# Softmax by compact reciprocals: dividing the probabilities, and exponentials that read PSUM head by head

## The chip, the core and the metric

The kernel runs on one core of one Trainium2 chip. The metric is the device time of one execution in microseconds. The engines in the text are TensorE (PE; its weight loads are PEld), VectorE (DVE), ScalarE (ACT), GpSimd (POOL) and the DMA queues of SyncE (SP).

## The reference, cut to what matters

32 sequences of 93 tokens (16 image patches, 77 text tokens) of width 192 pass one transformer block; all data is fp32. Two attentions stand in a row, and both end in a softmax:

```python
# outer attention, 12 heads of 64, causal
scores = einsum('bqhe,bkhe->bhqk', q, k) / sqrt(64)
pattern = softmax(where(causal, scores, -inf), axis=-1)
z = einsum('bhqk,bkhe->bqhe', pattern, v);  h = h + z @ W_O + b_O
...
# inner attention of the feed-forward block, 12 heads of 16, not causal
att = softmax(einsum('bhqd,bhkd->bhqk', q, k) * 16 ** -0.5, axis=-1)
o = einsum('bhqk,bhkd->bhqd', att, v);  x = x + o @ proj_w + proj_b
...
# then layernorm, gate, top 2 of 8 experts, gelu MLPs, weighted sum
```

Before the block stand an image projection and a text embedding; after the attentions stand the experts.

## The kernel before, in words

Text and image features are built first (to about 120 us), then the attentions run, then the experts (from about 1000 us). Only the attentions are touched.

**Bodies.** The attentions work on groups of 4 sequences, 8 groups, and are pipelined over "bodies" n = 0 to 9: body n does the outer attention of group n (part a), the inner attention of group n-1 (part b) and the routing of group n-2 (part c). Body 0 has a alone, body 1 has a and b, bodies 2 to 7 have all, body 8 has b and c, body 9 has c. Bodies 3 to 6 are a hardware loop (`attn_bodies`, L438). Every engine has its own instruction list; order between engines is by semaphores alone, and each engine takes its list in order.

**Fronts.** A body begins with its projections q, k, v of both attentions (`front_of`, L150), dense products on PE.

**Units and steps.** Then come up to 12 units, a0, b0, a1, b1 and so on (`units_of`, L130). A unit holds 8 heads: two score banks of 4 heads, 96 queries by 93 keys each (`s_bank[j]`). The work of a unit is spread over steps, by lags (`LAG_T`, `LAG_PV`, `LAG_PROJ`, L115). At step s PE does, in this order: the scores of unit s (`scores`, L1402; 8 products L1412 for an a unit, 2 wide ones L1421 for a b unit), the product with v of unit s-3 (L1493 to L1508), the transposes of unit s-2 (L1516), and after most units a projection of unit s-4 (`posts_of`, L136): wo after an a unit (12 products, L1530), pj after a b unit (6, L1533), and twice a body the turns of the next group's n.

**The softmax of a unit before.** An a unit: DVE adds the causal mask while it moves the scores out of PSUM (L1168). A b unit: ACT copies them out (L916). Then for both: DVE takes the maximum of each row (L1172), POOL subtracts it (`shift`, L736, L741), ACT takes the exponential (L921), PE transposes (L1516), ACT copies the transposed e into `eT` (L927). PE multiplies `eT` by v into `z_bank[0]` (L1498, L1506) and, with as many products again, by a block of ones into `z_bank[1]` (L1500, L1508): the second bank then holds each row's sum, repeated over all partitions of its head. DVE takes the reciprocal of the whole second bank (L1180, 128 by 384 for an a unit, 128 by 192 for a b unit) and multiplies the first by it into `z1T` or `z2T` (L1182). PE's next product waits until both banks are read (L1492).

**What else stands in these lists.** POOL scatters rows to the experts, one indirect DMA at each of the first eight steps of bodies 2 to 9 (`scatter`, L744, L751), and adds residual rows (L760). DVE does the routing of part c before the units (`route`, L1091), the normalisation of the next group at step 3 (L1161, L1046), and the sums after each projection (L1189, L1196).

## Time and profile before

| | us |
|---|---|
| median of 3 runs | 1344.57 (1343.88 to 1348.25) |
| the profiled execution | 1343.67 |
| its span | 1341.7 |
| busy in it: PE, PEld | 1096.3, 960.9 |
| busy in it: DVE, ACT, POOL | 841.7, 463.2, 477.1 |
| DVE reciprocals L1180, 96 of them | 187.5 |
| POOL subtractions L741, 192 of them | 150.8 |
| ACT exponentials L921, 192 of them | 91.2 |

A busy time is the sum of an engine's instructions; it says nothing of who waits for whom. The chain that ended last does: it is followed back from the last instruction, at each step to what released it. PE's ends are modelled, since its products are pipelined. The granted clock is the share of TensorE's full speed that was granted in a stretch, between 0.5 (1.2 GHz) and 1 (2.4 GHz).

### The profile page before, as it was taken

The numbers are of one execution on the slowest core, as the hardware profiler recorded it, in microseconds if no ns is written. First come the engines' busy times: TensorE is split into PE (matmuls) and PEld (weight loads), VectorE is DVE, ScalarE is ACT, GpSimd is POOL, SyncE is SP. The second block draws the span as 40 slices with busy tenths as digits, with TensorE's granted clock in tenths as the row PEclk, the third lists the DMA queues.
The fourth block names the chain that finished last, engine by engine and source line by source line (L and its number), as shares of the span: only waits on it lengthen the run. The fifth ranks groups of instructions, "written<-read, shape, count | busy, mean of one in ns | idle before, by whom it ended". The sixth has DMA issues, their size and how long they took to land.

```text
span 1341.7 us, 26871 instructions
## 1 busy us (share of the span) xinstructions
PE 1096.3 (82%) x9349; PEld 960.9 (72%) x9349; DVE 841.7 (63%) x1785; ACT 463.2 (35%) x1003; POOL 477.1 (36%) x488
## 2 busy tenths in 40 slices
PE   2777989889888979889888898896842999999991
PEld 1656877677777769668678777775541889999991
DVE  4386564876786775775875876677661445555554
ACT  1343424434433423433442343441411233333330
POOL 5540204325625523622732552553632112222120
PEclk9877779989799689789689778977665899999996
DMA  8401000000000000000000000000007711111128
GB/s 185 94 26 48 1 1 9 2 9 12 17 10 12 17 5 16 17 4 19 14 6 20 8 12 10 5 15 10 12 19 191 189 40 38 41 41 38 41 73 247
DMA packets 63905, 52.83 MB, mean 39 GB/s; under 512 B 29616, under 2 KB 58341, under 8 KB 63798
## 3 DMA queue, kind: packets, MB, share of 16 engines
q1 hardware_dynamic: 42931, 36.00, 10.7%
q0 software_dynamic: 11024, 12.83, 3.6%
q10 hardware_dynamic: 9842, 2.57, 0.9%
q8 instruction: 68, 1.11, 0.4%
q14 instruction: 40, 0.32, 0.1%
HBM read 32.79 MB, written 18.48 MB: 38 GB/s over the span
## 4 chain that ended last, share of the span: by engine, by line
PE 50%; DVE 22%; issue 12%; DMA 7%; POOL 5%; ACT 1%; ACTq 1%; DVEq 1%; SPq 0%; POOLq 0%
PE bank L1373 10%; PE bank L1562 9%; DVE zinv L1180 9%; PE bank L1574 7%; PE bank L1530 5%; PE bank L1516 3%; PE bank L1498 2%; DMA y_d<-y_row,xt 2%; PE bank L1421 2%; POOL score L741 2%; PE bank L1506 2%; PE bank L1500 2%; DVE smax L1172 2%; POOL xs_d L751 2%; DVE z1T L1182 1%
## 5 line engine op out<-in xcount | busy, mean ns | idle before, releaser
L1180 DVE RECIPROCAL zinv<-bank 128x384 f32<-128x384 f32 (+1 forms) x96 | 187.5, 1954 | 47.3 <-PE bank L1500 27.1
L741 POOL TENSOR_TENSOR score<-score,smax 96x372 f32<-96x372 f32 x192 | 150.8, 806 | 164.3 <-DVE smax L1172 163.4
L1562 PE MATMUL bank<-xT,w_now 96*128 96x128 f32 (+1 forms) x1296 | 157.3, 278 | 3.3 <-DVE w_now L483 1.8
L1562 PEld LDWEIGHTS bank<-xT,w_now 96*128 96x128 f32 (+1 forms) x1296 | 154.7, 194 | 4.4 <-DVE xT L1262 3.9
L927 ACT COPY eT<-bank 93x384 f32<-93x384 f32 x192 | 84.9, 475 | 175.4 <-PE bank L1516 175.4
L802 POOL DMA_INDIRECT y_d<-y_row,xt x54 | 51.9, 961 | 244.3 <-DVE y_row L1285 244.3
L1574 PE MATMUL bank<-w_now,hidT 128*128 128x192 f32 x648 | 118.1, 334 | 0.0
L1172 DVE TENSOR_REDUCE smax<-score 96x4 f32<-96x372 f32 x192 | 93.6, 527 | 37.5 <-ACT score L916 37.5
L1262 DVE TENSOR_SCALAR xT<-bank,g2col,b2col 96x128 f32<-96x128 f32 x108 | 39.1, 402 | 122.0 <-PE bank L1548 122.0
L1516 PE MATMUL bank<-ident,score 96*93 96x96 f32 x768 | 114.8, 309 | 0.2 <-ACT score L921 0.2
L1516 PEld LDWEIGHTS bank<-ident,score 96*93 96x93 f32 x768 | 95.7, 209 | 17.5 <-issue 8.4
L1574 PEld LDWEIGHTS bank<-w_now,hidT 128*128 128x128 f32 x648 | 107.6, 195 | 0.3
L946 ACT ACTIVATE hidT<-bank 128x384 f32<-128x384 f32 x108 | 52.7, 491 | 149.9 <-PE bank L1562 149.9
L921 ACT ACTIVATE score<-score 96x372 f32<-96x372 f32 x192 | 91.2, 516 | 25.1 <-POOL score L741 25.0
L751 POOL DMA_INDIRECT xs_d<-rows,posi x64 | 85.2, 1331 | 28.6 <-issue 17.1
L1498 PE MATMUL bank<-eT,v 93*64 93x96 f32 x768 | 77.9, 287 | 16.6 <-DVE z2T L1182 9.3
L768 POOL TENSOR_TENSOR k2bd<-k2T,head_rows 128x1536 f32<-128x1536 f32 x16 | 43.9, 2747 | 117.8 <-ACT k2T L905 117.8
L1498 PEld LDWEIGHTS bank<-eT,v 93*64 93x64 f32 x768 | 52.7, 162 | 45.6 <-issue 38.1
L1530 PE MATMUL bank<-wo,z1T 128*96 128x192 f32 x384 | 85.1, 382 | 0.1
L1506 PE MATMUL bank<-eT,v 93*32 93x96 f32 x768 | 41.8, 297 | 52.6 <-DVE z1T L1182 49.7
L1530 PEld LDWEIGHTS bank<-wo,z1T 128*96 128x96 f32 x384 | 73.7, 200 | 5.2 <-DVE h_res L1189 0.3
L1500 PE MATMUL bank<-eT,ones_first 93*64 93x96 f32 x768 | 75.9, 281 | 0.0
(237 smaller groups left out, 2228.3 us busy)
## 6 DMA issues: line engine op xcount, KB each, us to landing
experts_w<-in_L_ffn_w SPq DMA_DIRECT2D x16, 576.0 KB
xt<-xs_d SPq DMA_DIRECT2D x54, 97.0 KB, 2.0
r_d<-h_keep SPq DMA_DIRECT2D x8, 279.0 KB
txt_d<-txt_h SPq DMA_DIRECT2D x22, 84.0 KB, 1.7
h_in<-txt_d SPq DMA_DIRECT2D x8, 231.0 KB
last_r<-r_d SPq DMA_DIRECT2D x3, 576.0 KB, 7.7
last_ya<-y_d SPq DMA_DIRECT2D x3, 576.0 KB, 8.3
last_yb<-y_d SPq DMA_DIRECT2D x3, 576.0 KB, 6.9
```

Source lines behind the costliest of these rows:

```text
L741: pool.tensor_tensor(score[:, at, :, 0:S], score[:, at, :, 0:S], smax[:, at].unsqueeze(2).broadcast_to([SL, UH, S]), ALU.subtract).then_in ...
L751: pool.indirect_dma_start(out=xs_d, out_offset=bass.IndirectOffsetOnAxis(ap=posi[0:S, choice, g:g + 1], axis=0), in_=rows[0:S, choice, g, ...
L921: act.activation(score[:, k % 3 * 2 + j, :, 0:S], score[:, k % 3 * 2 + j, :, 0:S], ACT.Exp).then_inc(s["exp_done"], 1)
L1172: dve.tensor_reduce(smax[:, k % 3 * 2 + j], score[:, k % 3 * 2 + j, :, 0:S], AX.X, ALU.max).then_inc(s["smax_done"], 1)
L1180: dve.reciprocal(zinv[:, 0:width], z_bank[1][:, 0:width]).then_inc(s["zinv_done"], 1)
L1373: ins = pe.matmul(to, a.bitcast(F32R), b.bitcast(F32R), start=first and k == 0, stop=last and k == len(products) - 1)
L1498: pe.matmul(z_bank[0][64 * j:64 * j + 64, own], v1[0:S, 2 * half + g, 2 * c + j, :], eT[0:S, k % 2 * 2 + j, own], start=True, stop=True)
L1500: ins = pe.matmul(z_bank[1][64 * j:64 * j + 64, own], ones_first[0:S, 0:64], eT[0:S, k % 2 * 2 + j, own], start=True, stop=True)
L1516: ins = pe.transpose(t_bank[j][0:S, h * SL:(h + 1) * SL], score[:, k % 3 * 2 + j, h, 0:S], ident[0:SL, 0:SL])
L1530: ins = pe.matmul(bank[0:SL, 0:D], z1T[:, g // 2, A_ENTRIES.index((g % 2, c)), :], wo[:, c, :], start=c == 0, stop=c == PAIRS - 1)
L1562: ins = pe.matmul(banks[2 + h][:, j * 128:(j + 1) * 128], w1_now[0:HALF + c, p % 2, c, first:first + 128], xT[0:HALF + c, p % 2, c, :], st ...
L1574: ins = pe.matmul(banks[6 + par][:, 0:D], hidT[:, par, c * 128:(c + 1) * 128], w2_now[:, par, c * D:(c + 1) * D], start=c == 0, stop=c == ...
```

## The change

The softmax is divided earlier. The rows' sums are taken before the transpose, where a row of 93 probabilities lies in one partition, so that a unit has 96 by 8 sums and as many reciprocals; POOL multiplies the probabilities by them (`norm`), and the product with ones and the reciprocal of a bank are gone. `z_bank` holds one unit in each of its two banks, and ACT copies it out.

For a units, DVE sums the rows after the exponential. For b units (the inner attention) q is negated, so that the bank holds minus the scores; DVE takes the minimum straight from PSUM, and ACT takes exp(-x + minimum) from PSUM, one head at a time with the minimum as bias vector, and writes the sum of the row as it goes. Copy and subtraction are gone there. The order on ACT changes too: at step s the exponentials of a unit s-1 stand first, then those of b unit s, then the copy of z of unit s-3, then the copies into `eT` of unit s-2.

```diff
@@ buffers @@
-        smax = sb("smax", [SL, 6, UH])
+        smax, ssum, sinv = (sb(f"s{n}", [SL, 3, 2, UH]) for n in ("max", "sum", "inv"))
-        zinv = sb("zinv", [128, UH * SL])
@@ POOL: shift, body @@
-                if 0 <= k < len(b.units):
+                if 0 <= k < len(b.units) and b.units[k][0] == "a":
...
+            def norm(b, k):
+                if 0 <= k < len(b.units):
+                    pool.wait_ge(s["sinv_done"], b.units_before + k + 1)
+                    for j in range(2):
+                        at = k % 3 * 2 + j
+                        pool.tensor_tensor(score[:, at, :, 0:S], score[:, at, :, 0:S], sinv[:, k % 3, j].unsqueeze(2).broadcast_to([SL, UH, S]),
+                                           ALU.mult).then_inc(s["normed"], 1)
...
                     shift(b, step)
+                    norm(b, step - 1)
                     scatter(b, step)
@@ ACT: body @@
-                        act.mul(q2T[:, k, :], bank[:, 0:GT], DH2 ** -0.5).then_inc(free, 1)
+                        act.mul(q2T[:, k, :], bank[:, 0:GT], -DH2 ** -0.5).then_inc(free, 1)
...
+                    k = step - LAG_T + 1
+                    if 0 <= k < len(b.units) and b.units[k][0] == "a":
+                        for j in range(2):
+                            act.wait_ge(s["shifted"], b.a_units_to(k) * 2 + j + 1)
+                            act.activation(score[:, k % 3 * 2 + j, :, 0:S], score[:, k % 3 * 2 + j, :, 0:S], ACT.Exp).then_inc(s["exp_done"], 1)
                     k = step
                     if 0 <= k < len(b.units) and b.units[k][0] == "b":
                         for j in range(2):
-                            act.wait_ge(s["score_done"], (b.units_before + k) * 2 + j + 1)
+                            act.wait_ge(s["smax_done"], (b.units_before + k) * 2 + j + 1)
                             at_least(act, s["et_done"], (b.units_before + k) * 2 - 5 + j)
-                            act.copy(score[:, k % 3 * 2 + j, :, 0:S], s_bank[j][0:SL, 0:UH * SL].rearrange("p (h t) -> p h t", h=UH)[:, :, 0:S]).then_inc(s["score_out"], 1)
-                    k = step - LAG_T + 1
+                            for h in range(UH):
+                                ins = act.activation(score[:, k % 3 * 2 + j, h, 0:S], s_bank[j][0:SL, h * SL:h * SL + S], ACT.Exp, scale=-1.0,
+                                                     bias=smax[:, k % 3, j, h:h + 1], accum_out=ssum[:, k % 3, j, h:h + 1])
+                            ins.then_inc(s["exp_done"], 1)
+                    k = step - LAG_PV
                     if 0 <= k < len(b.units):
-                        for j in range(2):
-                            act.wait_ge(s["shifted"], (b.units_before + k) * 2 + j + 1)
-                            act.activation(score[:, k % 3 * 2 + j, :, 0:S], score[:, k % 3 * 2 + j, :, 0:S], ACT.Exp).then_inc(s["exp_done"], 1)
+                        kind, half, i = b.units[k]
+                        act.wait_ge(s["pv_done"], b.units_before + k + 1)
+                        dst = z1T[:, half, UH * i:UH * i + UH, :] if kind == "a" else z2T[:, half, 2 * i:2 * i + 2, :]
+                        act.copy(dst.rearrange("p a b -> p (a b)"), z_bank[k % 2][:, 0:(UH if kind == "a" else 2) * SL]).then_inc(s["z_out"], 1)
@@ DVE: body @@
+                        for j in range(2):
...
+                            if b.units[k][0] == "a":
+                                dve.tensor_tensor(score[:, at, :, 0:S], scores, causal[:, :, 0:S], ALU.add).then_inc(s["score_out"], 1)
+                            else:
+                                dve.tensor_reduce(smax[:, k % 3, j], scores, AX.X, ALU.min).then_inc(s["smax_done"], 1)
                         if b.units[k][0] == "a":
...
+                    k = step - LAG_T + 1
                     if 0 <= k < len(b.units):
-                        dve.reciprocal(zinv[:, 0:width], z_bank[1][:, 0:width]).then_inc(s["zinv_done"], 1)
-                        dve.wait_ge(s["zinv_done"], b.units_before + k + 1)
-                        dve.tensor_tensor(dst.rearrange("p a b -> p (a b)"), z_bank[0][:, 0:width], zinv[:, 0:width], ALU.mult).then_inc(s["z_out"], 1)
+                        if b.units[k][0] == "a":
+                            for j in range(2):
+                                dve.wait_ge(s["exp_done"], (b.units_before + k) * 2 + j + 1)
+                                dve.tensor_reduce(ssum[:, k % 3, j], score[:, k % 3 * 2 + j, :, 0:S], AX.X, ALU.add).then_inc(s["sums_done"], 1)
...
+                        dve.reciprocal(sinv[:, k % 3].rearrange("p j h -> p (j h)"), ssum[:, k % 3].rearrange("p j h -> p (j h)")).then_inc(s["sinv_done"], 1)
@@ PE: scores, body @@
-                at_least(pe, s["score_out"], (b.units_before + k) * 2)
+                if k == 0 or b.units[k - 1][0] == "a":
+                    at_least(pe, s["score_out"], b.a_units_to(k) * 2)
+                if k == 0 or b.units[k - 1][0] == "b":
+                    at_least(pe, s["exp_done"], (b.units_before + k) * 2)
...
-                        at_least(pe, s["z_out"], b.units_before + k)
+                        at_least(pe, s["z_out"], b.units_before + k - 1)
...
-                                for j in range(2):
-                                    ins = pe.matmul(z_bank[1][64 * j:64 * j + 64, own], ones_first[0:S, 0:64], eT[0:S, k % 2 * 2 + j, own], start=True, stop=True)
...
-                            pe.wait_ge(s["exp_done"], (b.units_before + k) * 2 + j + 1)
+                            pe.wait_ge(s["normed"], (b.units_before + k) * 2 + j + 1)
```

Two places show what moves. On ACT, within one round (an a unit and a b unit) in the middle of the loop's body, the order was, from the copy of a b unit's first bank on:

```order
L916 COPY score<-bank 96x4x93
L914 REGISTER_ALU
L82 REGISTER_ALU
L916 COPY score<-bank 96x4x93
L920 ISA
L921 ACTIVATE score<-score 96x4x93
L920 REGISTER_ALU
L921 ACTIVATE score<-score 96x4x93
L927 COPY eT<-bank 93x384 x2
L921 ACTIVATE score<-score 96x4x93 x2
L927 COPY eT<-bank 93x384 x2
```

and is now, from the second exponential of the a unit on:

```order
L933 ACTIVATE score<-score 96x4x93
L937 ISA
L82 REGISTER_ALU
L940 ACTIVATE score,ssum<-bank,smax 96x93 x4
L937 REGISTER_ALU
L82 REGISTER_ALU
L940 ACTIVATE score,ssum<-bank,smax 96x93 x4
L948 COPY z1T<-bank 128x384
L954 COPY eT<-bank 93x384 x2
L946 REGISTER_ALU
L948 COPY z2T<-bank 128x192
```

The b unit's bank was read by a copy that stood ahead of everything else in its step; it is now read by eight exponentials that stand behind the a unit's, and the copies of z and `eT` stand behind them.

On DVE, at step 3 of the loop's body, where the next group's h is normalised (L1046 before, L1073 now), the order was:

```order
L1172 TENSOR_REDUCE smax<-score 96x4 x2
L1046 TENSOR_SCALAR n<-h_in,ln_mv,ln_rstd 96x192 x4
L1171 ISA
L1172 TENSOR_REDUCE smax<-score 96x4
L1171 REGISTER_ALU
L1172 TENSOR_REDUCE smax<-score 96x4
L1180 RECIPROCAL zinv<-bank 128x384
L1182 TENSOR_TENSOR z1T<-bank,zinv 128x384
```

and is now:

```order
L1203 TENSOR_REDUCE smax<-score 96x4
L1213 RECIPROCAL sinv<-ssum 96x8
L1073 TENSOR_SCALAR n<-h_in,ln_mv,ln_rstd 96x192 x4
L1193 ISA
L82 REGISTER_ALU
L1199 TENSOR_REDUCE smax<-bank 96x4
L1193 REGISTER_ALU
L82 REGISTER_ALU
L1199 TENSOR_REDUCE smax<-bank 96x4
L1209 TENSOR_REDUCE ssum<-score 96x4 x2
L1213 RECIPROCAL sinv<-ssum 96x8
```

The four normalisations stand ahead of the same unit's row reduction as before, which now reads the bank itself.

## Rows read from the trace of the kernel before

**Rows 1.** The page, part 4: chain that ended last, shares of the span by line.

```profile
PE bank L1373 10%; PE bank L1562 9%; DVE zinv L1180 9%; PE bank L1574 7%; PE bank L1530 5%; PE bank L1516 3%; PE bank L1498 2%; DMA y_d<-y_row,xt 2%; PE bank L1421 2%; POOL score L741 2%; PE bank L1506 2%; PE bank L1500 2%; DVE smax L1172 2%; POOL xs_d L751 2%; DVE z1T L1182 1%
```

**Rows 2.** Windows, unit stages of bodies 1 to 7; columns: us, busy by engine, granted clock, DMA.

```profile
643.89:716.92 73.03, 62.00 (x681) 50.50 (x680) 53.77 (x80) 27.31 (x63) 33.02 (x37) 0.77 0.04 10
...
sum 490.98, PE 406.18 PEld 330.31 DVE 366.71 ACT 189.22 POOL 219.36; mean PE 58.02 PEld 47.19 DVE 52.39 ACT 27.03 POOL 31.34
```

**Rows 3.** Windows, unit stages of body 0 and of body 8.

```profile
148.93:194.91 45.98, 40.06 (x393) 35.85 (x392) 33.46 (x45) 13.08 (x27) 9.44 (x12) 0.70 0.01 1
...
951.65:985.42 33.77, 28.00 (x289) 18.95 (x288) 19.53 (x38) 16.14 (x37) 22.60 (x24) 0.70 0.09 19
```

**Rows 4.** Timeline of body 5, marks of its rounds; columns: start us, us, engine, line, operation.

```profile
643.89 0.92 PE L1412 MATMUL bank<-kT,qT 64*96 64x96 f32 x16
...
646.17 1.00 DVE L1168 TENSOR_TENSOR score<-bank,causal 96x372 f32<-96x372 f32 x2
...
649.10 1.60 PE L1412 MATMUL bank<-kT,qT 64*96 64x96 f32 x16 [0.99 <-ACT score L916]
...
658.27 1.60 PE L1412 MATMUL bank<-kT,qT 64*96 64x96 f32 x16
...
668.92 1.60 PE L1412 MATMUL bank<-kT,qT 64*96 64x96 f32 x16
...
680.92 0.92 PE L1412 MATMUL bank<-kT,qT 64*96 64x96 f32 x16
...
684.06 2.12 PE L1530 MATMUL bank<-wo,z1T 128*96 128x192 f32 x12
...
690.21 0.92 PE L1412 MATMUL bank<-kT,qT 64*96 64x96 f32 x16
...
715.71 1.21 PE L1533 MATMUL bank<-wp,z2T 128*96 128x192 f32 x6 [0.19 <-DVE h_res L1189]
```

**Rows 5.** Timeline of body 5, PE: products, transposes and wo at both clock levels.

```profile
664.64 0.59 PE L1498 MATMUL bank<-eT,v 93*64 93x96 f32 x4
...
667.40 1.59 PE L1516 MATMUL bank<-ident,score 96*93 96x96 f32 x8
...
673.63 3.26 PE L1530 MATMUL bank<-wo,z1T 128*96 128x192 f32 x12
...
686.93 0.39 PE L1498 MATMUL bank<-eT,v 93*64 93x96 f32 x4
...
688.40 0.90 PE L1516 MATMUL bank<-ident,score 96*93 96x96 f32 x8
```

**Rows 6.** Instruction groups by shape, 300 to 1000 us: DVE and POOL; mean ns behind busy.

```profile
L741 POOL TENSOR_TENSOR score<-score,smax 96x372 f32<-96x372 f32 x156 | 122.5, 806 | 113.8 <-DVE smax L1172 112.9
...
L751 POOL DMA_INDIRECT xs_d<-rows,posi x56 | 74.7, 1335 | 10.7 <-issue 10.7
...
L1172 DVE TENSOR_REDUCE smax<-score 96x4 f32<-96x372 f32 x156 | 76.0, 527 | 35.0 <-ACT score L916 35.0
...
L1046 DVE TENSOR_SCALAR n<-h_in,ln_mv,ln_rstd 96x192 f32<-96x192 f32 x20 | 15.9, 851 | 0.0
...
L1046 DVE TENSOR_SCALAR n<-h_res,ln_mv,ln_rstd 96x192 f32<-96x192 f32 x24 | 7.5, 371 | 0.0
```

**Rows 7.** The same view, ACT; the last row is the timeline's, two exponentials in a row.

```profile
L921 ACT ACTIVATE score<-score 96x372 f32<-96x372 f32 x156 | 74.0, 516 | 21.4 <-POOL score L741 21.4
...
L888 ACT ACTIVATE rc_ex<-rc_gap 96x4 f32<-96x4 f32 x8 | 1.6, 204 | 16.7 <-DVE rc_gap L1111 16.7
...
L891 ACT ACTIVATE qT<-bank,bq 128x384 f32<-128x384 f32 x34 | 19.8, 581 | 38.0 <-PE bank L1373 38.0
...
L900 ACT ACTIVATE q2T<-bank 128x384 f32<-128x384 f32 x14 | 6.9, 491 | 32.1 <-PE bank L1466 32.1
...
L927 ACT COPY eT<-bank 93x384 f32<-93x384 f32 x156 | 69.1, 475 | 135.8 <-PE bank L1516 135.8
...
658.75 0.92 ACT L921 ACTIVATE score<-score 96x372 f32<-96x372 f32 x2
```

35 lines of the change are left out of this document (17 added, 18 removed).

## The prediction

> **What bounds the kernel now.** The chain of waits by line [rows 1] is read first: the touched lines are on it (the reciprocal L1180 alone 9%), so the change acts on the path and not beside it. Next come the windows. From its first a-scores to its last projection I call a body's work its unit stage; the seven bodies 1 to 7 spend 490.98 us in it, body 5 for example 73.03 [rows 2], body 0 (a units only) 45.98 and body 8 (b units only) 33.77 [rows 3]. Nothing else in the program is touched, so 570.73 of the 1341.7 us of span can move. The reader is to see in rows 2 that PE is busy 62.0 of 73.03 us at a granted clock of 0.77, and DVE 53.8: PE leads, yet part of its time is waiting and part is half clock.
>
> The timeline of body 5 [rows 4] gives the rounds. A round is one a unit and one b unit; its mark is the start of the a-scores. The six rounds take 5.21, 9.17, 10.65, 12.00 and 9.29 us, and 26.71 from the last mark to the end (715.71 + 1.21). A score matmul of 1.60 us stands at 1.2 GHz, one of 0.92 at 2.4 GHz: rounds 2 to 4 begin at the low level, round 5 at the high one. There the reciprocal hides mostly under the transposes, the projection and the scores.
>
> **The change, part by part.** *PE loses the product with ones.* An a unit's 32 products take 2.76 us at the low level and 1.47 at the high one, start to the next transposes; half of them go, so 1.38 and 0.74 stay [rows 5]. A b unit has half the columns; I take half, 0.69 and 0.37. Transposes take 1.52 (start to the next scores, rows 5 and 4) and 0.90, a wo projection 3.26 and 2.12 [rows 5, 4].
>
> *DVE* loses 96 reciprocals of a whole bank and 96 multiplies, and gains for each a unit two sums, priced as the maxima at 0.53 [rows 6], and for every unit a reciprocal of 8 columns, estimated at 0.2 from the smallest ACT row (0.204, rows 7). A b unit's minimum now reads PSUM; 0.53 too, since the masked add, which reads PSUM, takes 1.00 for two [rows 4].
>
> *POOL* loses 96 subtractions (b units) and gains 192 multiplies of the same shape at 0.81 [rows 6]. In a round with scatters it does six of these and two scatters of 1.34, 7.5 us: under the rounds below, so I price it at nothing, its cover being a round of 8.4 or more.
>
> *ACT* loses the b copy and the wide b exponential; it gains eight exponentials of 93 columns per b unit, which also add up their row, and the copies of z. This is the unknown that decides; call e the time per head. A wide exponential takes 0.516 us, two in a row 0.92, so one more costs 0.40 [rows 7], and 372 columns at (0.516 - 0.204) / 368 = 0.85 ns are 0.316 of it; so 0.09 is fixed, and 93 columns give 0.17. A bias vector adds 0.581 - 0.491 = 0.09 [rows 7]. Reading the sum is in no row. From below it is free: e = 0.26. From above nothing overlaps, and it is one more smallest instruction: 0.204 + 0.079 + 0.09 + 0.20 = 0.57. I take for it what the other optional operand, the bias, adds: **e = 0.35**, eight of them 2.80 us.
>
> **Where the new wait is.** The a-scores of a round are now queued on PE behind the b unit's eight exponentials, since these read the score banks; before, a copy freed them. On ACT these stand behind the a unit's exponentials, and these wait for add, maximum and subtraction. I allow 0.1 for each hand-over between engines (no row gives it alone; 0 or 0.2 moves a round by 0.5). So, in body 5:
>
> Round 1: DVE is busy with routing for 2.28 us after the mark [rows 4], then two adds 1.00, a maximum 0.53, two subtractions 1.61, an exponential 0.52, 2.80, hand-overs 0.3: 9.04.
> Round 2: a-scores 1.60, adds 1.00, maxima 1.05, four normalisations at 0.85 [rows 6], which stand ahead of the b minimum on DVE, minimum 0.53, 2.80, 0.3: 10.68.
> Round 3: 1.60 + 1.00 + 0.53 + 1.61 + 0.52 + 2.80 + 0.4 = 8.46.
> Round 4, where PE's wo projection delays the b-scores: 1.60 + 0.69 + 1.52 + 3.26, first score bank 0.45, minimum 0.53, 2.80, 0.2: 11.05.
> Round 5, high level, counted from the end of the exponentials: a z copy 0.48 and two eT copies 0.85 (0.475 each less an overlap of 0.1, rows 7) hold the next product, 0.2, then 0.37 + 0.90 + 2.12 + 0.46 + 0.53 + 2.80 + 0.1: 8.81.
> From the last mark: 0.92 + 1.00 + 0.53 + 1.61 + 0.52 + 2.80 + 0.3 = 7.68 to the end of the exponentials; copies 1.33 and 0.1; then PE with a b product, transposes, wo and half an n turn at the low level, 0.69 + 1.52 + 3.26 + 0.5; and at the high one 0.74 + 0.90 + 1.21 + 0.37 + 2.12 + 0.5 + 1.21: 22.13.
>
> Sum 70.17 against 73.03. What was a 2.5 us stall on the reciprocal becomes a stall of about 3 us on the exponentials; the gain is that PE has fewer products behind it. Bodies 2 to 6 are taken alike, 350.9; body 1 has no routing (1.26 less, 68.9), body 7 no normalisation and no turns (3.2 less, 66.95): together 486.7, **4.3 less** than 490.98. Body 0 has no exponentials head by head: its first transposes start 7.45 after the mark (two a-scores of 0.92, two pairs of adds of 1.00, a pair of maxima and a pair of sums of 1.05 each, 0.2, a multiply 0.81, hand-overs 0.5), then PE's own work follows, 15.0 at the low level (four transposes, three scores, three products), a wait of 0.7, and 15.1 with three further products, two transposes, two turns, two copies and four projections (the first 2.7, since the clock rises in it): 38.3, **7.7 less**. Body 8 is all exponentials: routing as in round 1 and the first unit, 2.3 + 0.53 + 2.80 + 0.2; four periods of 0.80 (half a b-score at the low level) + 0.53 + 2.80 + 0.3 = 4.43; the last unit 4.33; a tail of copies 1.25, of 0.69 + 1.52 + 1.86 at the low level (a pj projection 1.21, scaled as wo is) and of 0.37 + 0.90 + 0.85 + 0.2 + 0.37 + 1.21 + 1.21 at the high one: 38.3, **4.5 more**. Total -7.5 us on the profiled execution's 1343.67: **1336.2 us**. (That execution stands 0.9 below the median of the runs, 1344.57.) One step of 0.01 in e moves 384 groups of it on the path (48 in each of bodies 1 to 8), 3.8 us; the sum is zero at e = 0.37.
>
> **A rule on the port.** The normalisations of the next group take 0.85 where POOL works beside them and 0.37 where it does not [rows 6]. The Trainium skill, page "SBUF — State Buffer", section "Who interferes with whom", says that VectorE in a two-port mode and GpSimd hold one shared port in turn, each for a whole instruction; these rows agree. By that rule the added multiplies could stand ahead of each normalisation once more, 0.81 x 4 in round 2 of bodies 2 to 6: 16 us.
>
> **The rivals.** *Reading the sum is free* (e = 0.26): 384 x 0.09 = 34.6 less, 1301.6. For it speaks that two exponentials in a row overlap by 0.11; against it, that a bias is paid for. The Trainium skill, page "ScalarE: Activation LUTs", section "What ACT_TABLE_LOAD costs", gives 0.28 us plus 0.833 ns per column with a bias vector and an overlap of 0.093, which makes 0.264 us per head and 1303 us; the bias here, 0.09, agrees with its 0.093, and it names no price for the sum. Chance 0.22.
> *The sum breaks the overlap* (other side): then e = 0.37 + 0.09 = 0.46, 42.2 more, 1378; at the upper end 0.57 it would be 1421. It decides from e = 0.37 on, and every exponential of 48 b units then holds the a-scores longer than the removed stall did. For it: the result must be complete before it is read. Chance 0.24.
> *The clock stays low in round 5*: with fewer products PE does less ahead of the projection. The round then costs what round 4 does, 11.05, and 0.35 more for its b-scores: 2.6 more in seven bodies, 1354. Chance 0.06. The reverse, no fall before the tail's first projection, would give 2.1 x 7 = 15 less, 1321, and is within the forecast.
> *POOL or its port binds*: 16 us as above, 1352. Chance 0.06.
> That the work isn't removed as said is excluded by the order of instructions on each engine, which shows the new rows and no reciprocal of a bank.
>
> **The numbers.** The forecast (e from 0.31 to 0.39, the clock as now or a little better; 1321 to 1352) has 0.42; in it, beyond the 0.3% (4 us) that a measurement of this kernel can tell, 0.28 faster, 0.11 within, 0.03 slower. With the rivals: faster 0.28 + 0.22 = 0.50; same 0.11 + 0.02 + 0.02 = 0.15; slower 0.35. The range runs from 1303, just above the free sum, to 1372, just below the broken overlap, and leaves out about 0.2.
>
> **What would show it.** Right: the exponentials of 93 columns 0.33 to 0.39 apart, PE's a-scores waiting for them in each round, no PE wait for DVE's z, body 8 longer and body 0 shorter by 6 to 9 us, DVE's busy time down by over 150. Wrong: heads under 0.30 or over 0.42 apart; body 8 no longer than before; a-scores waiting for POOL; or the granted clock of the unit stages well off 0.8.

## The result, and the profile after

The changed kernel takes 1311.55 us (median of 4 runs, 1309.19 to 1313.9) against 1346.41 on the same chip before: ratio 0.9735, interval 0.9697 to 0.9773, faster. A second set of runs gave 0.9753 (0.9713 to 0.9793). The profiled execution took 1313.9 us, its span is 1311.8. The forecast was 1336.2 with a range of 1303 to 1372: right in sign, and the time lies in the range, but the gain is 35 us where 7.5 were forecast.

First part 1 of the page of the changed kernel (engine, busy us, share, instructions):

```profile
PE 1056.9 (81%) x7813; PEld 911.1 (69%) x7813; DVE 671.4 (51%) x1785; ACT 544.0 (41%) x1675; POOL 550.8 (42%) x584
```

DVE lost 170 us of busy time, POOL and ACT gained 74 and 81. The windows of the changed kernel, over the unit stages of body 0, body 1, body 5 and body 8, and the sum over bodies 1 to 7 (columns as in rows 2):

```profile
157.67:193.03 35.36, 30.29 (x295) 26.60 (x295) 21.48 (x50) 16.28 (x33) 18.71 (x24) 0.81 0.00 1
224.44:286.72 62.28, 48.53 (x489) 37.75 (x488) 30.99 (x73) 37.34 (x147) 31.48 (x41) 0.86 0.00 1
622.74:692.56 69.82, 55.15 (x489) 42.81 (x488) 32.89 (x80) 37.36 (x147) 42.21 (x49) 0.73 0.04 8
915.20:955.28 40.08, 27.98 (x193) 17.53 (x192) 9.51 (x28) 22.67 (x115) 22.59 (x24) 0.62 0.07 15
...
sum 470.12, PE 373.23 PEld 290.06 DVE 223.69 ACT 260.30 POOL 283.83; mean PE 53.32 PEld 41.44 DVE 31.96 ACT 37.19 POOL 40.55
```

Against [rows 2, 3]: bodies 1 to 7 went from 490.98 to 470.12 (-20.9), body 0 from 45.98 to 35.36 (-10.6), body 8 from 33.77 to 40.08 (+6.3). That makes -25.2. The span moved by -29.9, and the difference is not in the unit stages at all. Between them lie the fronts, which the change does not touch. First the windows of the kernel before, from the last projection of bodies 3, 4 and 5 to the next a-scores, then the same of the changed kernel for bodies 3 and 4:

```profile
498.67:536.97 38.30, 35.14 (x188) 31.91 (x188) 23.28 (x83) 13.30 (x26) 13.76 (x10) 0.91 0.06 17
607.49:643.89 36.40, 33.59 (x189) 30.38 (x189) 23.27 (x83) 13.30 (x26) 13.71 (x10) 0.95 0.07 18
716.92:753.51 36.59, 33.59 (x188) 30.37 (x189) 23.26 (x83) 13.30 (x26) 13.72 (x10) 0.95 0.06 17
```

```profile
487.90:520.43 32.53, 32.04 (x189) 28.83 (x188) 21.76 (x83) 13.28 (x26) 13.66 (x10) 1.00 0.06 18
590.19:622.74 32.55, 32.06 (x188) 28.83 (x189) 21.75 (x83) 13.28 (x26) 13.69 (x10) 1.00 0.06 18
```

38.30, 36.40 and 36.59 became 32.5 each: 13.7 us. These three are the places where the hardware loop goes back; the fronts ahead of bodies 2, 3 and 7, behind no way back, took 32.5 to 32.7 before and after. The rest of the sum is the first stage of the program: body 0 begins at 157.67 us where it began at 148.93. No line of that stage changed, and it is not the kernel: in a second profile of the changed kernel body 0 begins at 153.56, and in those of the other runs below anywhere from 147.75 to 157.62. For that reason the experiments also give the **attention stretch**, from the first a-scores of body 0 to the last projection of body 8: 836.5 us before, 797.6 after (799.3 in a second profile of the changed kernel).

Now the rounds. PE's timeline of the changed kernel, body 5, the marks and the last projection (the columns of rows 4; behind them the idle time and who ended it):

```profile
622.74 0.92 PE L1446 MATMUL bank<-kT,qT 64*96 64x96 f32 x16
...
631.24 1.60 PE L1446 MATMUL bank<-kT,qT 64*96 64x96 f32 x16 [4.28 <-ACT score L940]
...
641.00 1.60 PE L1446 MATMUL bank<-kT,qT 64*96 64x96 f32 x16 [2.12 <-ACT score L940]
...
649.91 1.60 PE L1446 MATMUL bank<-kT,qT 64*96 64x96 f32 x16 [0.47 <-ACT score L940]
...
662.03 0.92 PE L1446 MATMUL bank<-kT,qT 64*96 64x96 f32 x16 [0.85 <-ACT score L940]
...
670.75 0.92 PE L1446 MATMUL bank<-kT,qT 64*96 64x96 f32 x16 [0.85 <-ACT score L940]
...
691.35 1.21 PE L1563 MATMUL bank<-wp,z2T 128*96 128x192 f32 x6 [0.19 <-DVE h_res L1220]
```

The rounds take 8.50, 9.76, 8.91, 12.12, 8.72 and 21.81 (691.35 + 1.21 - 670.75). Each a-score group but the first waits for the exponentials of the b unit, as forecast. What PE waits for in all, before (line of the waiting work, releaser: us, times, longest):

```profile
PE bank L1506 <- DVE z1T L1182: 49.7, 42, 2.5
...
PE bank L1498 <- DVE z2T L1182: 9.3, 8, 1.2
PE bank L1373 <- issue: 9.0, 3, 3.2
...
PE bank L1498 <- DVE z1T L1182: 3.6, 4, 2.5
...
PE bank L1498 <- ACT eT L927: 3.4, 6, 0.9
...
PE bank L1506 <- ACT eT L927: 1.6, 1, 1.6
...
PE bank L1506 <- DVE z2T L1182: 1.3, 2, 1.1
```

and after:

```profile
PE bank L1446 <- ACT score L940: 56.9, 35, 4.3
...
PE bank L1538 <- ACT eT L954: 18.2, 23, 2.1
...
PE bank L1455 <- ACT score L940: 11.5, 5, 4.4
PE bank L1546 <- POOL score L758: 8.9, 13, 2.0
```

64 us of waits for z (49.7 + 9.3 + 3.6 + 1.3) became 68 us of waits for the exponentials (56.9 + 11.5). Beside them the waits for `eT`, whose copies now stand behind the exponentials on ACT, rose from 5.0 us (3.4 + 1.6) to 18.8 (18.2 and 0.6 on L1532). The three waits "issue" ahead of L1373, the first line of the front, are gone; "issue" is time in which the engine waited for nothing that the profile shows. How the exponentials stand on ACT, round 5 of body 5:

```profile
668.06 0.34 ACT L940 ACTIVATE score<-bank,smax 96x93 f32<-96x93 f32 x1 [1.33 <-DVE smax L1199]
668.29 0.19 ACT L940 ACTIVATION_READ_ACCUMULATOR score<-bank,smax 96x1 f32 x1
668.38 0.32 ACT L940 ACTIVATE score<-bank,smax 96x93 f32<-96x93 f32 x1
668.61 0.19 ACT L940 ACTIVATION_READ_ACCUMULATOR score<-bank,smax 96x1 f32 x1
668.70 0.33 ACT L940 ACTIVATE score<-bank,smax 96x93 f32<-96x93 f32 x1
```

Reading the sum is an instruction of its own, of 0.19 to 0.21 us. The heads start 0.31 us apart (639.89 - 638.64 over four in round 2 of the same body is 0.313): e = 0.313.

### The profile page after: what moved, and what is told of

It reads as the page before. It is cut to its first block, busy times and chain, and to the rows that moved or that the text cites. A ratio compares the mean times of both kernels' runs of the same rounds, so it can differ in the third digit from the quotient of the medians.

```text
span 1311.8 us, 24761 instructions
## 1 busy us (share of the span) xinstructions
PE 1056.9 (81%) x7813; PEld 911.1 (69%) x7813; DVE 671.4 (51%) x1785; ACT 544.0 (41%) x1675; POOL 550.8 (42%) x584
## 4 chain that ended last, share of the span: by engine, by line
PE 42%; issue 18%; POOL 14%; DVE 9%; DMA 8%; ACT 6%; ACTq 1%; DVEq 1%; SPq 0%; POOLq 0%
PE bank L1592 9%; PE bank L1604 7%; PE bank L1404 6%; ACT score L940 5%; POOL score L758 5%; PE bank L1560 4%; POOL xs_d L768 3%; POOL score L750 3%; PE bank L1546 3%; DMA r_d<-h_keep 2%; PE bank L1446 2%; DMA y_d<-y_row,xt 2%; PE bank L1455 2%; DVE txt_h L1052 1%; DMA last_yb<-y_d 1%
## 5 line engine op out<-in xcount | busy, mean ns | idle before, releaser
L758 POOL TENSOR_TENSOR score<-score,sinv 96x372 f32<-96x372 f32 x192 | 150.5, 805 | 49.1 <-DVE sinv L1213 48.7
L940 ACT ACTIVATE score<-bank,smax 96x93 f32<-96x93 f32 x384 | 122.1, 332 | 56.6 <-DVE smax L1199 49.8
L1546 PE MATMUL bank<-ident,score 96*93 96x96 f32 x768 | 120.9, 317 | 9.5 <-POOL score L758 8.9
L1546 PEld LDWEIGHTS bank<-ident,score 96*93 96x93 f32 x768 | 100.0, 216 | 30.0 <-issue 16.4
L750 POOL TENSOR_TENSOR score<-score,smax 96x372 f32<-96x372 f32 x96 | 75.3, 803 | 80.8 <-DVE smax L1203 80.8
L1446 PE MATMUL bank<-kT,qT 64*96 64x96 f32 x768 | 59.5, 312 | 59.0 <-ACT score L940 56.9
L1196 DVE TENSOR_TENSOR score<-bank,causal 96x372 f32<-96x372 f32 x96 | 47.7, 537 | 107.8 <-PE bank L1446 107.5
L1446 PEld LDWEIGHTS bank<-kT,qT 64*96 64x96 f32 x768 | 49.8, 212 | 74.3 <-ACT score L940 69.4
L940 ACT ACTIVATION_READ_ACCUMULATOR score<-bank,smax 96x1 f32 x384 | 76.9, 200 | 0.0
L1455 PE MATMUL bank<-k2bd,q2T 64*96 64x384 f32 x192 | 55.8, 666 | 25.7 <-DVE score L1196 14.2
```

The source lines that it names most:

```text
L750: pool.tensor_tensor(score[:, at, :, 0:S], score[:, at, :, 0:S], smax[:, k % 3, j].unsqueeze(2).broadcast_to([SL, UH, S]), ALU.subtract).t ...
L758: pool.tensor_tensor(score[:, at, :, 0:S], score[:, at, :, 0:S], sinv[:, k % 3, j].unsqueeze(2).broadcast_to([SL, UH, S]), ALU.mult).then_ ...
L940: ins = act.activation(score[:, k % 3 * 2 + j, h, 0:S], s_bank[j][0:SL, h * SL:h * SL + S], ACT.Exp, scale=-1.0, bias=smax[:, k % 3, j, h: ...
L1446: ins = pe.matmul(s_bank[j][0:SL, at * SL:(at + 1) * SL], qT[rows_j, c, own], kT[rows_j, c, own], start=True, stop=True)
L1455: pe.matmul(s_bank[j][0:SL, 0:UH * SL], q2T[rows_j, u // 2, (2 * half + g) * SL:(2 * half + g + 1) * SL], k2bd[rows_j, u // 2, :, 2 * half ...
L1546: ins = pe.transpose(t_bank[j][0:S, h * SL:(h + 1) * SL], score[:, k % 3 * 2 + j, h, 0:S], ident[0:SL, 0:SL])
```

## The experiments

Three questions: does the loop's way back explain the 13.7 us outside the units; what did each part of the change bring; and what do the exponentials head by head cost, with and without their sum. The ratios are to the kernel before on the same chip.

### The loop's way back: written out before, in pairs after

```diff
# e1_before_unrolled: the kernel before
-            with eng.Fori(FIRST_FULL + 1, LAST_FULL + 1) as i:
-                body(Body(FIRST_FULL, i))
+            for n in range(FIRST_FULL + 1, LAST_FULL + 1):
+                body(Body(n, n))
# e2_after_pairs: the changed kernel
-            with eng.Fori(FIRST_FULL + 1, LAST_FULL + 1) as i:
-                body(Body(FIRST_FULL, i))
+            with eng.Fori(0, (LAST_FULL - FIRST_FULL) // 2) as i:
+                for d in range(2):
+                    body(Body(FIRST_FULL, i * 2 + (FIRST_FULL + 1 + d)))
```

> The kernel before, with bodies 3 to 6 written out one after the other instead of in a hardware loop; no other change of the work. Theory L (the stall belongs to the loop's way back: PE's list of the next body is not at hand behind the branch): the stretches from the last projection of bodies 3, 4 and 5 to the next a-scores fall from 38.3, 36.4 and 36.6 us to the 32.5 that bodies 1, 2 and 6 show, 13.7 us together, so about 1332.5 us (ratio 0.990). Rival W (something in the work of these fronts is late, a transfer or the routing): the stretches stay as they are and the time is that of before, ratio 1.00.

Measured: 1327.7 us, 0.9857 (0.9807 to 0.9908). The windows between bodies 3 and 4, 4 and 5, 5 and 6:

```profile
507.45:540.14 32.69, 32.05 (x188) 28.83 (x189) 21.47 (x85) 13.30 (x26) 13.97 (x10) 1.00 0.07 18
607.40:640.09 32.69, 32.05 (x189) 28.84 (x189) 22.00 (x85) 13.31 (x26) 13.81 (x10) 1.00 0.07 18
712.23:744.89 32.66, 32.02 (x189) 28.81 (x189) 21.48 (x85) 13.31 (x26) 13.98 (x10) 1.00 0.07 18
```

All three are at 32.7, so theory L holds. Half of the gain of the change, 17.4 us of 35, is to be had from the old kernel without any change of its work; the attention stretch went from 836.5 to 816.3.

> The changed kernel, with the hardware loop over pairs of bodies (3 and 4, then 5 and 6), so that the loop's list on PE is twice as long and it is gone back once; no other change of the work. Theory L (a list that is short enough stays at hand, as in the changed kernel; a long one is fetched anew): the stretch between bodies 4 and 5 rises from 32.5 to 36 to 38 us, those between 3 and 4 and between 5 and 6 stay at 32.5, and the time is 4 to 6 us above the changed kernel's 1311.6, 1315.5 to 1317.5 (ratio to before 0.977). Rival W (the fronts got shorter for a reason in the work): all stretches stay at 32.5, 1311.6 (ratio 0.974).

Measured: 1313.15 us, 0.9766 (0.9719 to 0.9813), with runs from 1303.45 to 1322.52: the time alone says nothing. The trace does. The window between bodies 4 and 5, and what PE waits for in it:

```profile
587.30:622.07 34.77, 32.02 (x189) 28.81 (x189) 21.75 (x83) 13.31 (x26) 13.70 (x10) 1.00 0.07 19
```

```profile
PE bank L1405 <- issue: 2.8, 1, 2.8
```

The same wait of 2.8 us is back, at the one place where the loop now goes back; the stretches between 3 and 4 and between 5 and 6 stay at 32.53. That front grew by 2.2 us and not by the 3.5 to 5.5 expected: before, the fronts behind such a wait also ran at a granted clock of 0.91 to 0.95, here at 1.00. The length of PE's list tells the cases apart. A body of the kernel before issues 681 products and 680 weight loads in its units and 189 and 189 in its front, 1739; the changed one 1355. The instruction queue shows it (packets, MB, share), from 380 us to the start of body 7's units, before:

```profile
q8 instruction: 38, 0.62, 0.6%
```

and after:

```profile
q8 instruction: 7, 0.11, 0.1%
```

Before, a list is fetched anew in each turn of the loop; after, it is not. Written out (e1), the old kernel moves the same 38 packets in this stretch and PE has no such wait: it takes the way back to make the fetch cost time. The Trainium skill, page "Runtime: NRT & Kernel Launch", section "Instruction fetch mechanics", says that a taken branch whose target is not in the engine's current window of instructions forces a fetch before execution goes on; these rows agree, at 2.8 to 3.2 us a time. The same section gives PE 2048 instructions; here a list of 1739 products and loads (other instructions not counted) did not stay, one of 1439 (e11 further down) did.

### The two parts apart

```diff
# e4_compact_only: the changed kernel, ACT and PE (POOL subtracts, DVE takes the maximum and sums for b units too)
-                            act.wait_ge(s["smax_done"], (b.units_before + k) * 2 + j + 1)
+                            act.wait_ge(s["score_done"], (b.units_before + k) * 2 + j + 1)
...
-                            for h in range(UH):
-                                ins = act.activation(score[:, k % 3 * 2 + j, h, 0:S], s_bank[j][0:SL, h * SL:h * SL + S], ACT.Exp, scale=-1.0,
-                                                     bias=smax[:, k % 3, j, h:h + 1], accum_out=ssum[:, k % 3, j, h:h + 1])
-                            ins.then_inc(s["exp_done"], 1)
+                            act.copy(score[:, k % 3 * 2 + j, :, 0:S], s_bank[j][0:SL, 0:UH * SL].rearrange("p (h t) -> p h t", h=UH)[:, :, 0:S]).then_inc(s["score_out"], 1)
```

> The changed kernel with b units as before up to their sums (ACT copies the bank out, DVE takes the maximum from the copy, POOL subtracts, one wide exponential per bank), their sums taken by DVE; compact reciprocals, POOL's multiplies and ACT's copies of z stay. Theory H (the exponentials head by head are a price in this change: PE waits 56.9 + 11.5 us for them): the a-scores no longer wait for them, body 8 falls from 40.1 to 33 us or less, 1275 to 1300 us in all. Rival P (POOL needs the subtraction of b units gone: in rounds with scatters it would do eight passes of 0.80 and two scatters of 1.34, 9.1 us, against rounds of 8.5 to 12): PE's transposes wait for POOL, and the time is 1315 to 1340 us.

Measured: 1287.4 us, 0.9557 (0.9495 to 0.9618). Theory H holds for the time: the compact reciprocals alone are worth 58 us (the loop's part among them), and the exponentials head by head with their sums cost 24 of them. Body 8 came down to 36.24 us only, not to 33. The rival's mechanism is in the trace all the same, without deciding:

```profile
PE bank L1533 <- POOL score L758: 49.3, 50, 3.7
```

With the subtraction of b units back on POOL, PE waits 49 us for POOL's multiplies, where the changed kernel waits 68 for ACT.

```diff
# e5_before_heads: the kernel before, ACT and DVE (shift for a units only; PE's scores behind a b unit wait for exp_done)
-                            act.copy(score[:, k % 3 * 2 + j, :, 0:S], s_bank[j][0:SL, 0:UH * SL].rearrange("p (h t) -> p h t", h=UH)[:, :, 0:S]).then_inc(s["score_out"], 1)
+                            for h in range(UH):
+                                ins = act.activation(score[:, k % 3 * 2 + j, h, 0:S], s_bank[j][0:SL, h * SL:h * SL + S], ACT.Exp, scale=-1.0,
+                                                     bias=smax[:, k % 3 * 2 + j, h:h + 1])
+                            ins.then_inc(s["exp_done"], 1)
...
+                                dve.tensor_reduce(smax[:, k % 3 * 2 + j], scores, AX.X, ALU.min).then_inc(s["smax_done"], 1)
```

> The kernel before with only the b units' exponentials taken head by head from PSUM (minimum from PSUM, no copy, no subtraction), without the sums, which the product with ones still gives. Theory H (they are a price): the a-scores wait for eight exponentials of 0.22 to 0.26 us where they waited for two copies; slower than before, 1350 to 1375 us, and the stretches behind bodies 3 to 5 stay at 36 to 38 us. Rival C (taking the copy and POOL's subtraction out of the chain is itself the gain): 1320 to 1340 us.

Measured: 1350.45 us, 1.0032 (0.9996 to 1.0069). At the low end of theory H, far from rival C, and within what this measurement can tell from no change. The stretches behind bodies 3 to 5 stay long, 36.88, 37.50 and 37.72.

### The price of the sum

```diff
# e3_dve_sums: the changed kernel
-                                                     bias=smax[:, k % 3, j, h:h + 1], accum_out=ssum[:, k % 3, j, h:h + 1])
+                                                     bias=smax[:, k % 3, j, h:h + 1])
...
-                        if b.units[k][0] == "a":
-                            for j in range(2):
-                                dve.wait_ge(s["exp_done"], (b.units_before + k) * 2 + j + 1)
-                                dve.tensor_reduce(ssum[:, k % 3, j], score[:, k % 3 * 2 + j, :, 0:S], AX.X, ALU.add).then_inc(s["sums_done"], 1)
+                        for j in range(2):
+                            dve.wait_ge(s["exp_done"], (b.units_before + k) * 2 + j + 1)
+                            dve.tensor_reduce(ssum[:, k % 3, j], score[:, k % 3 * 2 + j, :, 0:S], AX.X, ALU.add).then_inc(s["sums_done"], 1)
```

> The changed kernel, but the eight exponentials of a b unit write no sum; DVE sums b units as it does a units (two more sums of 0.49 us per b unit on DVE, off the path). Theory A (the read of the sum is an instruction of its own that costs time: heads stand 0.313 us apart, of which the exponential with its bias alone is 0.22 to 0.26): heads come 0.05 to 0.09 closer, a group of eight ends 0.4 to 0.7 earlier, 48 of them: 1278 to 1293 us. Rival F (the 0.200 us of the read lie beside the next exponential and cost nothing): heads stay at 0.31 apart, 1309 to 1314 us.

Measured: 1272.3 us, 0.9462 (0.9423 to 0.9500), 40 us under the changed kernel beside it (1312.55), more than theory A gave. The timeline of ACT, round 5 of body 5, eight heads in one row:

```profile
643.91 1.91 ACT L940 ACTIVATE score<-bank,smax 96x93 f32<-96x93 f32 x8 [1.20 <-DVE smax L1199]
```

One takes 0.338, so they start (1.91 - 0.34) / 7 = 0.224 us apart, and reading the sum costs 0.313 - 0.224 = 0.09 of its 0.20 us. 384 such reads on the path make 34.6; beside them the granted clock of body 5's units is 0.81, where it was 0.73. So the larger part of the price is not the exponentials head by head but their sums: without them this form is 15 us better than the copy, the subtraction and the wide exponential (1287.4). Against one wide exponential from PSUM the heads still cost 19 us (e7 below, 1253.4 on the same chip).

### How long the bank is held

```diff
# e6_sub_dve: e3, DVE and ACT for b units (the minimum now counts bmin_done; PE's scores behind a b unit wait for smax_done)
+                                dve.wait_ge(s["bmin_done"], b.b_units_to(k) * 2 + j + 1)
+                                dve.tensor_tensor(score[:, at, :, 0:S], scores, smax[:, k % 3, j].unsqueeze(2).broadcast_to([SL, UH, S]), ALU.subtract).then_inc(s["smax_done"], 1)
...
+                            act.activation(score[:, k % 3 * 2 + j, :, 0:S], score[:, k % 3 * 2 + j, :, 0:S], ACT.Exp, scale=-1.0).then_inc(s["exp_done"], 1)
# e7_one_min: e3, DVE and ACT for b units
+                                dve.tensor_reduce(smax[:, k % 3, j, 0:1], scores, AX.XY, ALU.min).then_inc(s["smax_done"], 1)
...
+                            act.activation(score[:, k % 3 * 2 + j, :, 0:S], s_bank[j][0:SL, 0:UH * SL].rearrange("p (h t) -> p h t", h=UH)[:, :, 0:S], ACT.Exp, scale=-1.0,
+                                           bias=smax[:, k % 3, j, 0:1]).then_inc(s["exp_done"], 1)
```

> The changed kernel with b units' minimum and subtraction both on DVE straight from PSUM (0.49 and about 0.5 us a bank), one wide exponential per bank, sums on DVE. The score bank is free when DVE has subtracted, about 2.0 us behind the first minimum's start instead of 3.2. Theory H (how long the bank is held by the b unit is what costs): 1270 to 1290 us, body 8 under 36 us. Rival D (DVE, with some 7 us of work per round of 8.5 to 9, now comes late with the a units' masked adds): 1295 to 1320 us, and PE's b-scores wait longer for DVE's add.

Measured: 1285.4 us, 0.9541 (0.9506 to 0.9577). In the range of theory H, yet 13 us above e3, whose exponentials hold the bank as long: in round 4 of body 5 the a-scores follow 2.43 us behind the first minimum here (645.14 to 647.57) and 2.61 there (635.26 to 637.87). The shorter hold is thus hardly one, since minimum and subtraction of two banks stand one behind the other on DVE; where the 13 us went was not taken apart. Part of it goes with the clock: in body 5 PE is busy 55.75 us with the same 489 products at a granted clock of 0.74, against 51.39 at 0.81 in e3; why the level differs is not shown.

> The changed kernel with one minimum per row for the four heads of a bank instead of four (the softmax is the same in exact arithmetic; a head whose scores lie far above the smallest minimum loses range), so that one wide exponential per bank reads PSUM with one bias; no sum is written, DVE takes the sums. The bank is free about 0.5 + 0.2 + 1.0 = 1.7 us behind the first minimum's start instead of 3.2. Theory H: 1260 to 1285 us, the lowest of these runs, body 8 under 34 us. Rival (PE's own work sets the rounds as soon as the wait is shorter than its cover): the same as with the subtraction on DVE within 5 us.

Measured: 1253.4 us, 0.9333 (0.9296 to 0.9370): the lowest median of the study, body 8 in 31.29 us, and 32 us below the subtraction on DVE, so the rival falls. A wide exponential with one bias takes 0.563 us a bank. Its price is in the expectation: the four heads of a bank share one minimum per row.

> The changed kernel itself, beside these three on one chip: 1309 to 1314 us, ratio to before 0.974; heads 0.313 us apart; if the clock's phase differs from one execution to the next, unit stages of 64 as well as of 70 us.

Measured: 1312.55 us, 0.9753 (0.9713 to 0.9793). Bodies 2 to 6 take 66.48 to 69.86 as in the first profile; a body of 64 did not show here.

### Are the products with ones what was gained?

```diff
# e9_ones_kept: the changed kernel, bodies written out as in e1; the same in b units, with blocks of 32
+                                for j in range(2):
+                                    pe.matmul(z_bank[k % 2][64 * j:64 * j + 64, own], ones_first[0:S, 0:64], eT[0:S, k % 2 * 2 + j, own], start=True, stop=True)
                                 for j in range(2):
                                     ins = pe.matmul(z_bank[k % 2][64 * j:64 * j + 64, own], v1[0:S, 2 * half + g, 2 * c + j, :], eT[0:S, k % 2 * 2 + j, own], start=True, stop=True)
```

> The changed kernel with the product with ones kept as mere work of PE (written into the unit's z bank and overwritten by the product with v), all bodies written out so that the loop's way back plays no part. Theory N (the gain is that PE has fewer products behind its waits): six a units and six b units a body bring back 1.38 or 0.74 and 0.69 or 0.37 us each, about 10 us a body, of which the waits for the exponentials (57 us in all) can hide a part: 1335 to 1360 us. Rival S (the gain is that the wait for DVE's reciprocal is gone, and the products lay beside the exponentials): under 15 us more, 1312 to 1327 us. In both the stretches between bodies stay at 32.5 us.

Measured: 1319.8 us, 0.9814 (0.9757 to 0.9871): rival S by the time. The windows of body 1 and body 5:

```profile
223.29:291.24 67.95, 57.07 (x681) 45.88 (x680) 30.97 (x73) 37.22 (x147) 31.49 (x41) 0.82 0.01 2
...
631.06:700.78 69.72, 60.55 (x681) 48.85 (x680) 32.43 (x78) 37.24 (x147) 42.21 (x49) 0.76 0.05 10
```

Body 5 takes 69.72 us with 681 products and 69.82 without the ones (489): there PE is busy 5.4 us longer, at a granted clock of 0.76 where the shorter list got 0.73, and nothing is gained by dropping them. Body 0 is 7.2 us longer with them, body 1 5.7, body 2 3.2, body 7 2.6. The stretch is 818.0, so the products are worth 20 us by the stretches, and all of it lies outside bodies 3 to 6; by the medians they are worth 8, with intervals that overlap (0.9757 to 0.9871 against 0.9697 to 0.9773).

These differences by body have to be held against what the changed code does by itself. Body 1 took 62.28 and 62.37 us in its two profiles but 67.01 in e2, body 7 62.45, 65.26 and 64.31, and two of the four bodies 3 to 6 of e2 took 64.3, not 69.8. So the gain in bodies 0 and 2 is clear of this scatter, in bodies 1 and 7 it is not, and that nothing is gained in bodies 3 to 6 holds where they run at the lower clock.

Between the old kernel written out (816.3) and this one (818.0) there is nothing by the stretches, and by the medians (1327.7 and 1319.8) intervals that overlap: with the same products on PE and no loop, the new softmax is not clearly faster than the old one. A wait for DVE's z went, a wait for ACT's sums came.

### ACT's copies, and PE's idle time

```diff
# e10_et_first: e7, ACT: the copy of z behind the copies into eT
-                    k = step - LAG_PV
-                    if 0 <= k < len(b.units):
...
                             act.copy(eT[0:S, k % 2 * 2 + j, :], t_bank[j][0:S, 0:UH * SL]).then_inc(s["et_out"], 1)
+                    k = step - LAG_PV
+                    if 0 <= k < len(b.units):
...
# e11_after_fill and e12_one_min_fill: PE, scores; for e12 {1: 12, 2: 13, 4: 4} and {1: 16, 2: 8}, on e7
+                if b.has_b:
...
+                    for f in range(({1: 12, 2: 22, 4: 8} if b.has_a else {1: 22, 2: 16}).get(k, 0)):
+                        pe.matmul(z_bank[k // 4][:, 0:GT], wq_hi[0:HALF, 0, 0:128].bitcast(F32R), nT[0:HALF, 0, :].bitcast(F32R), start=True, stop=True)
```

> The kernel with one minimum per row, with ACT's copies of eT ahead of its copy of z in each step. Theory O (the product that follows the a-scores waits 0.2 us and more for eT, which stands behind a z copy of 0.48): 5 to 10 us less than with one minimum alone, 1243 to 1248 us. Rival B (PE's own work sets the rounds, or the later z is waited for by the next product instead): 1250 to 1260 us.

Measured: 1255.7 us, 0.9292 (0.9225 to 0.9360), runs from 1240 to 1261: not to be told from one minimum alone (1253.4). The time cannot decide on theory O, but the trace speaks against it: body 5 takes 63.02 us against 63.00 in e7, and each of its rounds is within 0.03 us of that in e7.

> The changed kernel with products that nobody reads put into PE's waits of a body's first rounds (12 ahead of the first b-scores, 22 ahead of the second a-scores, 8 ahead of the third; 22 and 16 in body 8), 0.175 us each at 2.4 GHz, 0.32 at 1.2, a little less than the waits there (2.40, 4.28, 2.12 us). Theory K (PE is granted 1.2 GHz in rounds 2 to 4 because of these waits, so that a wait costs a second time): the level stays high, rounds of 9.76, 8.91 and 12.12 us in body 5 come down towards the 8.72 of round 5, 4.7 a body and more in body 8: 1270 to 1290 us. Rival G (the level falls all the same): the added products take 0.32 each, longer than the waits: 1315 to 1335 us.

Measured: 1301.8 us, 0.9692 (0.9641 to 0.9744), between the two theories. PE's timeline of body 5, the added products ahead of the second a-scores, then from the second b-scores to the third a-scores:

```profile
617.78 4.11 PE L1441 MATMUL bank<-nT,wq_hi 96*128 96x384 f32 x22
...
623.91 0.89 PE L1461 MATMUL bank<-k2bd,q2T 64*96 64x384 f32 x4 [0.34 <-DVE score L1196]
624.73 0.88 PE L1538 MATMUL bank<-eT,v 93*64 93x96 f32 x16
626.89 1.58 PE L1552 MATMUL bank<-ident,score 96*93 96x96 f32 x8 [1.27 <-POOL score L758]
628.18 2.91 PE L1441 MATMUL bank<-nT,wq_hi 96*128 96x384 f32 x8
631.01 1.60 PE L1452 MATMUL bank<-kT,qT 64*96 64x96 f32 x16
```

Filling the waits kept the high level through round 2 (b-scores of 0.89 us, where the changed kernel has 1.60), then the level fell after a wait of 1.27 us for POOL that had not been filled, and the next eight products took 2.91, where 22 had taken 4.11 before (eight of them 1.5). Attention stretch 790.5 against 797.6.

> The kernel with one minimum per row, with such products too (12 ahead of the first b-scores, 13 ahead of the second a-scores, 4 ahead of the third; 16 and 8 in body 8), against waits of 2.41, 2.67 and 1.43 us. Theory K: rounds 2 to 4 of body 5, 8.47, 8.37 and 11.27 us, come down to the 7.54 of round 5, 5.5 a body: 1210 to 1228 us. Rival G: 1255 to 1275 us.

Measured: 1258.9 us, 0.9380 (0.9321 to 0.9439): no gain over e7, theory K fails here and the time is that of rival G. Its rounds 2 to 5 in body 5 take 8.91, 8.37, 9.22 and 8.49. The next wait in line is POOL's, 12.7 us in e7 and here

```profile
PE bank L1547 <- POOL score L758: 29.7, 38, 2.0
```

## Why the prediction was right, and where it was wrong

The sign and the range hold, the size does not: 35 us were gained where 7.5 were forecast. The range is 69 us wide and would have held the time without the loop's part as well (1311.55 + 13.7 = 1325.3), so that the time lies in it says little for the mechanism.

**The sum per head: in its range, mis-sized by 0.037.** The forecast had e = 0.35 with 0.31 to 0.39; it is 0.313. The price of the sum was right, 0.09 measured against 0.09 taken. The term that was off is the exponential below it: 0.26 was estimated from the wide ones (0.17 and a bias of 0.09), and 0.224 is what heads without a sum show. At the prediction's 3.8 us for 0.01, 0.037 makes 14 us, on this side of the point from which it decides (0.37). Both rivals on e are out: the read is neither free (0.26) nor does it break the overlap (0.46). The sum from the Trainium skill's page "ScalarE: Activation LUTs", section "What ACT_TABLE_LOAD costs", 0.264 us a head, fits neither kind: 0.224 without the read, 0.313 with it.

**"Nothing else in the program is touched, so 570.73 of the 1341.7 us of span can move": wrong.** This is the step that failed. The fronts moved by 13.7 us at the loop's way back, because PE's list of a body became shorter; e1 shows it on the old kernel alone, e2 brings the wait back. The prediction's own numbers (x681 products in rows 2) and the waits "issue: 9.0, 3" of the trace of before would have told it, had the fronts inside the loop been compared with those outside (rows of the section on the result).

**"The gain is that PE has fewer products behind it": true in part.** It holds in bodies 0 and 2 (e9), and perhaps in 1 and 7. In bodies 3 to 6 the products lay where PE would else have waited, and the stage with them was granted the higher clock (0.76 against 0.73). The other half of that sentence held in sum: the stall on the reciprocal (64 us in all) became one on the exponentials (68). Not forecast was the wait for `eT` behind them, 5 us before and 19 after.

**The rounds.** Forecast for body 5: 9.04, 10.68, 8.46, 11.05, 8.81, 22.13, in sum 70.17; measured 8.50, 9.76, 8.91, 12.12, 8.72, 21.81, in sum 69.82. The 0.3 per round that e was too high is hidden by a term that was too low: "first score bank 0.45" (round 4; 0.46 in round 5, half a b-score of 0.80 in body 8). The b-scores' first bank is not done half way. In round 4 the minimum starts 1.09 us behind the scores (657.59 and 658.68), and the wo projection ahead of them took 3.97 us (653.62 to 657.59) where 3.26 was taken. In round 3 the same delay changes the path: the b unit's minimum starts at 646.57, 1.72 us behind its scores, so the heads wait for it and not for the a unit's exponentials, which end at 646.37 and which the forecast had as last. In body 8 after, score, first minimum, first exponential and the next score:

```profile
930.23 1.60 PE L1455 MATMUL bank<-k2bd,q2T 64*96 64x384 f32 x4 [1.78 <-ACT score L940]
931.86 0.99 DVE L1199 TENSOR_REDUCE smax<-bank 96x4 f32<-96x372 f32 x2 [3.80 <-PE bank L1455]
932.43 0.34 ACT L940 ACTIVATE score<-bank,smax 96x93 f32<-96x93 f32 x1 [1.52 <-DVE smax L1199]
935.13 1.60 PE L1455 MATMUL bank<-k2bd,q2T 64*96 64x384 f32 x4 [0.98 <-ACT score L940]
```

The minimum starts 1.63 us behind the scores, so the period is 4.90 and not 4.43 even with the cheaper heads, and body 8 took 40.08 where 38.3 was forecast. The trace of before had it: there ACT's copy began 1.0 us (high level) and 1.7 us (low) behind the same scores (686.11 and 687.10; 652.15 and 653.86).

**Body 0, bodies 1 and 7.** Body 0 gained 10.6 where 7.7 was forecast; bodies 1 and 7 came out at 62.28 and 62.45 where 68.9 and 66.95 were: body 1 was back at the high level at its fourth mark, where the fifth was taken (granted clock 0.86); of body 7's 4.5 e gives 1.8, and the rest was not taken apart. With the same code they took 67.01 and 64.31 in e2, so part of both is scatter.

**The other rivals.** POOL and its port did not bind: PE waits 8.9 us for POOL in all, and the four normalisations took 2.87 us in body 5 (0.72 each), less than the 0.85 assumed. That 0.85 is a mean of unlike ones: in body 5 before, the four lasted from 0.37 to 2.03 us; after, from 0.53 to 0.86, about one pass of POOL (0.80). The clock did not stay low in round 5 (marks of 0.92). Of the signs named ahead, five came as said: a-scores waiting for the heads in each round, no PE wait for DVE's z, body 8 longer, body 0 shorter (by 10.6, where 6 to 9 was said), DVE down by 170. Two did not: the heads are closer than 0.33, and the granted clock of body 5 is 0.73, below the 0.77 of before.

**The sum put together.** The unit stages of bodies 1 to 7 came out 16.6 us below the forecast (12.4 of it is e), body 0 2.9 below, body 8 1.8 above, the loop's way back 13.7 below, and the first stage of the program 8.7 above, which is chance: 22.7, against the 22.4 by which the span missed 1334.2. So the largest error that is understood is the loop's, and that the total missed by 22 and not by 31 is luck.

## What to carry to other kernels

Before calling a stretch untouched, compare it inside and outside a hardware loop: an edit that makes an engine's list longer or shorter can put a wait at the loop's way back or take it away (here 13.7 us, and 17 to 20 by unrolling the old kernel). A sum that an activation writes as it goes is an extra instruction of 0.20 us per head; on the engine that holds the bank it cost 40 us here, and two sums per unit on an engine with room cost nothing that showed. When a change trades one wait for another, price the new one in the same units first: 64 us of waits became 68, and taking the sums away from that place (1272 us, or 1253 with one minimum per row of a bank) gave more than the change itself.
